# Expert stage of a two-layer transformer kernel: weights copied into fixed buffers, first layer turned round

## The chip, the cores and the metric

The kernel runs on one NeuronCore of one Trainium2 chip. The metric is the device time of one execution in microseconds (us). The kernel before takes 1864.21 us, the median of three runs (1862.91 to 1864.43). All arithmetic is in float32.

## The reference, cut to what matters

A sequence x of 2 x 1024 rows of 256 numbers passes through a cross attention, a mixture of experts, a second cross attention and a second feed-forward layer. The change is in the mixture of experts:

```python
xn = (x - mu) * rsqrt(var + eps) * gamma + beta
probs = softmax(xn @ gate_w)                 # 8 experts
w, idx = top_k(probs, 2); w = w / sum(w)     # each row goes to 2 experts
h = gelu(xn @ w1[e] + b1[e])                 # 256 -> 1024, exact gelu
out_e = h @ w2[e] + b2[e]                    # 1024 -> 256
x = sum over the 2 experts of w * out_e + residual
```

## The kernel before, in words

`route` sorts the 4096 pairs of row and expert by expert, each expert's part filled up to a multiple of 128 rows, and scatters the normalised rows into `slot_rows` in HBM. The table `tile_expert` holds the expert number of each tile of 128 slots. `expert_tiles` (line 802) then works through SLOT_TILES = 40 tiles, one after another; all 8 experts' weights already lie in SBUF in `w1` and `w2`. `tail` gathers the results and does the rest of the network.

Call the parts of tile s on TensorE (PE) as follows. T(s), `turn_rows`, line 859: two 128x128 transposes of the tile's rows. ScalarE (ACT) takes them out of PSUM with gamma and beta, `rows_out`, line 919. F(s), `first_layer`, line 866: 4 matmuls of 512 columns; the 128 rows stand still in the array (stationary) and w1 streams past (moving), at an address read from the expert table into a register. The hidden rows come out with slots on the partitions. VectorE (DVE) adds b1, `add_b1`, line 956; ACT does the Gelu, line 926. H(s), `turn_hidden`, line 877: 8 transposes bring the 1024 hidden numbers onto the partitions; ACT and DVE each copy half of them to SBUF (`hidden_out`, lines 930 and 963). S(s), `second_layer`, line 887: 8 matmuls of 256 columns with the turned hidden rows stationary and w2 moving. DVE adds b2 (`add_b2`, line 969) and SyncE's (SP) queue stores the rows.

On PE the order is written out by hand (`step`, line 897): T(s+1), H(s), F(s+1), S(s), and so on, two tiles in each turn of a hardware loop, for two sets of buffers. The other engines follow in loops of their own, tied by semaphores. SP (line 830) loads for each tile the rows, b1 and b2 spread over 128 partitions, and stores the result of two tiles earlier. Each float32 matmul shows in the trace as two records of PE and two weight loads (PEld); a transpose shows as one of each.

Of the kernel before, what the change touches and what calls it, by code (L numbers as in the profile page):

```python
# [22 lines left out]
SLOT_TILES = 2 * (TILES + E // 2)  # L23
# [778 lines left out]
def expert_tiles(nc, a, ident, ps, gamma, beta, slots, results, tile_expert, weights):  # L802
# [3 lines left out]
    with ExitStack() as ctx:  # L806
# [16 lines left out]
        block = ctx.enter_context(nc.Block())

        @block.sync
        def _(sp):
            for s in rows_loaded + b1_loaded + b2_loaded + stored:
                sp.sem_inc(s, LEAD)

            def load(s, j, store):  # L830
                e = sp.value_load(tile_expert[0:1, ds(s, 1)], min_val=0, max_val=E - 1)
# [3 lines left out]
                sp.wait_ge(h_biased, s - 1 + LEAD)  # L835
                sp.dma_start(b1r[:, j, :], a["L0_ffn_b1"][ds(e, 1), :].partition_broadcast(P)).then_inc(b1_loaded[j], 16)
                sp.wait_ge(y_biased, s - 1 + LEAD)
                sp.dma_start(b2r[:, j, :], a["L0_ffn_b2"][ds(e, 1), :].partition_broadcast(P)).then_inc(b2_loaded[j], 16)
                if store:

                    sp.dma_start(results[ds((s - 2) * P, P), :], y[:, j, :]).then_inc(stored[j], 16)

            for j in range(2):
                load(j, j, False)
            with sp.Fori(1, NT // 2) as u:
                for j in range(2):
                    load(u * 2 + j, j, True)
            for j in range(2):
                sp.wait_ge(y_biased, NT - 1 + j + LEAD)
                sp.dma_start(results[(NT - 2 + j) * P:(NT - 1 + j) * P, :], y[:, j, :]).then_inc(stored[j], 16)  # L850
            for j in range(2):
                sp.wait_ge(stored[j], NT // 2 * 16 + LEAD)

        @block.tensor
        def _(pe):
            for s in (x_turned, h_done, g_turned, y_done):
                pe.sem_inc(s, LEAD)
# [8 lines left out]
            def first_layer(s, j):  # L866
                e = pe.value_load(tile_expert[0:1, ds(s, 1)], min_val=0, max_val=E - 1)
                pe.wait_ge(x_evac, s * DC + DC + LEAD)
                pe.wait_ge(h_biased, s - 1 + LEAD)
                for nb in range(2):  # L870
                    for c in range(DC):
                        mm = nc.tensor.matmul(ps[:, HB + 2 * j + nb, :], xt[:, j, c, :],  # L872
                                              w1[:, ds(e * (DC * FF) + (c * FF + nb * 512), 512)],
                                              start=(c == 0), stop=(c == DC - 1))
                mm.then_inc(h_done, 1)

            def turn_hidden(s, j):
# [9 lines left out]
            def second_layer(s, j):
                e = pe.value_load(tile_expert[0:1, ds(s, 1)], min_val=0, max_val=E - 1)
                pe.wait_ge(g_evac_act, s + 1 + LEAD)
                pe.wait_ge(g_evac_dve, s + 1 + LEAD)  # L890
                pe.wait_ge(y_biased, s + LEAD)
                for f in range(FC):
                    mm = nc.tensor.matmul(ps[:, YB, 0:D], hid_t[:, j, f, :], w2[:, ds(e * (FC * D) + f * D, D)],  # L893
                                          start=(f == 0), stop=(f == FC - 1))
                mm.then_inc(y_done, 1)

            def step(s, j, nxt):
                if nxt:
                    turn_rows(*nxt)
                turn_hidden(s, j)  # L900
                if nxt:
                    first_layer(nxt[0], nxt[2])
                second_layer(s, j)

# [3 lines left out]
            with pe.Fori(0, NT // 2 - 1) as u:
                step(u * 2, 0, (u * 2 + 1, u, 1))
                step(u * 2 + 1, 1, (u * 2 + 2, u + 1, 0))  # L910
            step(NT - 2, 0, (NT - 1, NT // 2 - 1, 1))
            step(NT - 1, 1, None)

        @block.scalar
        def _(act):
            for s in (x_evac, h_act, g_evac_act):
                act.sem_inc(s, LEAD)

            def rows_out(s, j):
                act.wait_ge(x_turned, s + 1 + LEAD)  # L920
                act.wait_ge(h_done, s - 1 + LEAD)
# [20 lines left out]

            rows_out(0, 0)
            gelu(0, 0)
            with act.Fori(0, NT // 2 - 1) as u:
                step(u * 2, 0, (u * 2 + 1, 1))
                step(u * 2 + 1, 1, (u * 2 + 2, 0))
            step(NT - 2, 0, (NT - 1, 1))
            step(NT - 1, 1, None)

        @block.vector
        def _(dve):
            for s in (h_biased, g_evac_dve, y_biased):
                dve.sem_inc(s, LEAD)

            def add_b1(s, u, j):
                dve.wait_ge(h_done, s + 1 + LEAD)
                dve.wait_ge(b1_loaded[j], (u + 1) * 16 + LEAD)
                dve.wait_ge(g_turned, s * 2 - 2 + LEAD)
                nc.vector.tensor_tensor(hid[:, j, :].rearrange("p (b n) -> p b n", b=2), ps[:, HB + 2 * j:HB + 2 * j + 2, :],  # L960
                                        b1r[:, j, :].rearrange("p (b n) -> p b n", b=2), ALU.add).then_inc(h_biased, 1)

            def hidden_out(s, j):
                dve.wait_ge(g_turned, s * 2 + 2 + LEAD)
                dve.wait_ge(y_done, s - 1 + LEAD)
                nc.vector.tensor_copy(hid_t[:, j, 4:8, :], ps[:, TB + 1, :].rearrange("p (f q) -> p f q", f=4)
                                      ).then_inc(g_evac_dve, 1)

            def add_b2(s, u, j):
                dve.wait_ge(y_done, s + 1 + LEAD)  # L970
                dve.wait_ge(b2_loaded[j], (u + 1) * 16 + LEAD)
                dve.wait_ge(stored[j], u * 16 + LEAD)
                nc.vector.tensor_tensor(y[:, j, :], ps[:, YB, 0:D], b2r[:, j, :], ALU.add).then_inc(y_biased, 1)

            def step(s, u, j, nxt):
                hidden_out(s, j)
                if nxt:
                    add_b1(*nxt)
                add_b2(s, u, j)

            add_b1(0, 0, 0)
            with dve.Fori(0, NT // 2 - 1) as u:
                step(u * 2, u, 0, (u * 2 + 1, u, 1))
                step(u * 2 + 1, u, 1, (u * 2 + 2, u + 1, 0))
            step(NT - 2, NT // 2 - 1, 0, (NT - 1, NT // 2 - 1, 1))
            step(NT - 1, NT // 2 - 1, 1, None)

# [647 lines left out]
```

## Time and profile before

| | us |
|---|---|
| median of the three timed runs | 1864.21 |
| the profiled execution's own time | 1864.47 |
| span of its instructions | 1862.7 |
| PE busy in the span | 1630.1 (88%) |
| DVE busy | 959.9 (52%) |
| ACT busy | 759.0 (41%) |
| GpSimd (POOL) busy | 475.5 (26%) |

The span runs from the first to the last instruction of one profiled execution. Attention fills it up to about 1040 us, routing follows, the expert stage runs from about 1236 to 1587 us, and the tail takes the rest. Busy time is the sum of what an engine's instructions took, so it counts no waits. "PEclk" is the clock granted to TensorE as a share of its full 2.4 GHz: 1.00 is that level and 0.50 the lower one, 1.2 GHz. A PE record's duration holds the time to pass through the array, so records overlap; the pace is read from the starts of following records.

### The profile page before, as it was taken

Reading aid. Unit: us, or ns where it says so; the run is one execution under the profiler, and the core shown is the slowest. Engines: PE = TensorE matmul, PEld = TensorE weight load, DVE = VectorE, ACT = ScalarE, POOL = GpSimd, SP = SyncE. Lnnn points to the kernel's source line nnn. Section 1 sums busy time; section 2 is a strip of 40 time slices with the busy share of each in tenths; the row PEclk is TensorE's granted clock in tenths of the full one; section 3 lists DMA queues with packets and bytes.
Section 4 is the critical chain, followed back from the end, with each engine's and each line's share of the span. In section 5 each row is a group of like instructions: output and inputs, shape, how many; then the busy total and the mean of one; then the engine's idle time right before and its main releaser. Section 6 shows DMA issues by size and latency. Waiting matters only on the chain. (4 is left out here: it accounts for less than half of the span.)

```text
span 1862.7 us, 27328 instructions
## 1 busy us (share of the span) xinstructions
PE 1630.1 (88%) x9257; PEld 1067.7 (57%) x9258; DVE 959.9 (52%) x1778; ACT 759.0 (41%) x1430; POOL 475.5 (26%) x517
## 2 busy tenths in 40 slices
PE   1799999999999999999999972229999999478998
PEld 0466666666666666666666652216666666345566
DVE  4355556555555555555565656202222222577875
ACT  1355455545554454545544531012222222234554
POOL 1132332333333323332333321330000000653220
PEclk9999999999999999999999995569999999699999
DMA  4100000000000000000000019133333332300000
GB/s 161 31 1 13 1 12 12 12 1 12 12 1 12 12 13 1 12 13 7 7 13 4 1 36 325 38 101 102 115 102 115 104 113 88 118 21 20 23 12 23
DMA packets 66432, 84.81 MB, mean 46 GB/s; under 512 B 7532, under 2 KB 56600, under 8 KB 66328
## 3 DMA queue, kind: packets, MB, share of 16 engines
q1 hardware_dynamic: 63256, 75.02, 12.4%
q0 software_dynamic: 3072, 8.39, 1.4%
q8 instruction: 66, 1.08, 0.2%
q14 instruction: 38, 0.31, 0.1%
HBM read 66.62 MB, written 16.78 MB: 45 GB/s over the span
## 5 line engine op out<-in xcount | busy, mean ns | idle before, releaser
L590 DVE TENSOR_SCALAR_CACHE_REDUCE at_probs<-ps,at_ctx_nmx 128x1024 f32<-128x1024 f32 x256 | 318.6, 1282 | 301.6 <-PE ps L380 301.6
L357 POOL TENSOR_SCALAR at_probs<-at_probs,at_rden 128x1088 f32<-128x1088 f32 x256 | 296.7, 1172 | 164.2 <-DVE at_rden L598 164.2
L532 ACT ACTIVATE at_pt<-ps 128x512 f32<-128x512 f32 x256 | 138.9, 595 | 487.1 <-PE ps L394 487.1
L525 ACT ACTIVATE at_probs<-at_probs,at_nmx 128x1088 f32<-128x1088 f32 x256 | 306.4, 1202 | 7.2 <-DVE at_probs L590 6.8
L394 PEld LDWEIGHTS ps<-ident,at_probs 128*128 128x128 f32 x2048 | 227.2, 141 | 119.1 <-issue 66.1
L394 PE MATMUL ps<-ident,at_probs 128*128 128x128 f32 x2048 | 272.8, 276 | 2.4 <-ACT at_pt L532 2.4
L380 PE MATMUL ps<-at_k_nat,at_q_nat 64*128 64x512 f32 x1024 | 254.4, 615 | 5.8 <-issue 2.6
L415 PE MATMUL ps<-at_pt,at_v_tok 128*64 128x256 f32 x2048 | 249.1, 385 | 0.0
L415 PEld LDWEIGHTS ps<-at_pt,at_v_tok 128*64 128x64 f32 x2048 | 135.8, 136 | 95.0 <-issue 37.7
L604 DVE COPY at_pt<-ps 128x512 f32<-128x512 f32 x256 | 164.4, 684 | 48.4 <-PE ps L394 48.4
L352 POOL COPY at_probs<-at_s_ctx 128x128 f32<-128x128 f32 x128 | 37.0, 289 | 541.1 <-PE ps L400 396.0
L872 PE MATMUL ps<-ex_w,ex_xt 128*128 x320 | 149.9, 612 | 8.1 <-ACT ex_xt L923 8.0
L380 PEld LDWEIGHTS ps<-at_k_nat,at_q_nat 64*128 64x128 f32 x1024 | 88.7, 186 | 115.3 <-issue 114.4
L893 PE MATMUL ps<-ex_w,ex_hid_t 128*128 x640 | 144.8, 379 | 1.0 <-ACT ex_hid_t L933 1.0
L960 DVE TENSOR_TENSOR ex_hid<-ps,ex_b1r 128x1024 f32<-128x1024 f32 x40 | 49.0, 1224 | 186.4 <-PE ps L872 186.4
L893 PEld LDWEIGHTS ps<-ex_w,ex_hid_t 128*128 128x128 f32 x640 | 121.5, 190 | 34.4 <-issue 19.9
L430 PE MATMUL ps<-ln_t,at_w_pair 128*128 128x512 f32 x256 | 122.0, 601 | 6.2 <-DMA at_w_pair<-in_L_xattn_Wkv 4.6
L1113 POOL DMA_INDIRECT tl_got<-slot_results,moe_slot x32 | 31.2, 974 | 363.8 <-POOLq L806 355.5
L928 ACT ACTIVATE ex_hid<-ex_hid 128x1024 f32<-128x1024 f32 x40 | 42.3, 1056 | 195.3 <-DVE ex_hid L960 195.3
L872 PEld LDWEIGHTS ps<-ex_w,ex_xt 128*128 128x128 f32 x320 | 58.3, 192 | 76.2 <-issue 76.2
L133 PE MATMUL ps<-ident,ln_stage 128*128 128x128 f32 x64 | 15.7, 427 | 73.1 <-DVE ln_stage L106 73.1
L923 ACT ACTIVATE ex_xt<-ps,vecs 128x128 f32<-128x128 f32 x80 | 32.2, 453 | 112.4 <-PE ps L863 112.4
(225 smaller groups left out, 1938.8 us busy)
## 6 DMA issues: line engine op xcount, KB each, us to landing
ex_b1r<-in_L_ffn_b SPq DMA_DIRECT2D x40, 512.0 KB, 3.8
ex_w<-in_L_ffn_w SPq DMA_DIRECT2D x16, 1024.0 KB, 12.8
slot_rows<-zero SPq DMA_DIRECT2D x1, 5120.0 KB, 16.5
ex_rows<-slot_rows SPq DMA_DIRECT2D x40, 128.0 KB, 2.1
ex_b2r<-in_L_ffn_b SPq DMA_DIRECT2D x40, 128.0 KB, 2.9
slot_results<-ex_y SPq DMA_DIRECT2D x40, 128.0 KB, 2.7
at_w_pair<-in_L_xattn_Wkv SPq DMA_DIRECT2D x32, 128.0 KB, 2.4
x_sb<-in_x SPq DMA_DIRECT2D x1, 2048.0 KB, 9.0
```

The source lines that it names most:

```text
L357: nc.gpsimd.tensor_scalar(cols, cols, rden[:, g % SLOTS, h:h + 1], 1.0, ALU.mult, ALU.mult).then_inc(normed, 1)
L380: mm = nc.tensor.matmul(ps[:, 2 * h + i, :], q_nat[r, k % 2, t * P:(t + 1) * P], k_nat[r, k % 2, i * 512:i * 512 + 512], start=True, stop= ...
L394: mm = nc.tensor.transpose(ps[:, TB + i, c * P:(c + 1) * P], probs[:, m % SLOTS, at:at + P], ident[:])
L415: mm = nc.tensor.matmul(ps[DH0 * h:DH0 * h + DH0, OB, 0:2 * P], v_tok[:, k % 2, c, DH0 * h:DH0 * h + DH0], pt[:, j % 2, h, c, :], start=Fa ...
L430: mm = nc.tensor.matmul(ps[:, bank, :], w_pair[:, k % 2, 0 if kind == "q" else 1, c, :], ln_t[:, c, b * TOK + i * 512:b * TOK + i * 512 + ...
L525: nc.scalar.activation(cols, cols, ACT.Exp, bias=nmx[:, s, h:h + 1], scale=-1.0, accum_out=den[:, s, h:h + 1]).then_inc(exp_done, 1)
L532: nc.scalar.activation(pt[:, (m // 2) % 2, 0, 4 * i:4 * i + 4, (m % 2) * P:(m % 2) * P + P], ps[:, TB + i, :].rearrange("p (c q) -> p c q" ...
L590: nc.vector.tensor_scalar(probs[:, s, token_cols(h)], psf[:, 1024 * h:1024 * h + TOK], -1.0, ctx_nmx[:, t // 4, c:c + 1], ALU.mult, ALU.mi ...
L604: nc.vector.tensor_copy(pt[:, (m // 2) % 2, 1, 4 * i:4 * i + 4, (m % 2) * P:(m % 2) * P + P], ps[:, TB + i, :].rearrange("p (c q) -> p c q ...
L872: mm = nc.tensor.matmul(ps[:, HB + 2 * j + nb, :], xt[:, j, c, :], w1[:, ds(e * (DC * FF) + (c * FF + nb * 512), 512)], start=(c == 0), st ...
L893: mm = nc.tensor.matmul(ps[:, YB, 0:D], hid_t[:, j, f, :], w2[:, ds(e * (FC * D) + f * D, D)], start=(f == 0), stop=(f == FC - 1))
L960: nc.vector.tensor_tensor(hid[:, j, :].rearrange("p (b n) -> p b n", b=2), ps[:, HB + 2 * j:HB + 2 * j + 2, :], b1r[:, j, :].rearrange("p ...
```

## The change

- DVE copies the expert's w1 (2048 numbers for each partition) into the fixed buffer `w1s` ahead of each tile's F, and its w2 (2048) into `w2s` ahead of each S. There is one buffer of each: a copy waits until the matmuls that read the one before are done. PE reads no register for an address any more.
- F has w1 stationary and the rows moving: 16 matmuls of 128 columns. The hidden numbers come out on the partitions, so H, both `hidden_out` and the buffer `hid` are gone.
- `add_b1` is gone. b1 is loaded once for all experts (64 rows of 128), turned once by PE, and enters the Gelu as its bias. ACT does 8 Gelus of 128x128 from PSUM for each tile instead of one of 128x1024.
- The order on PE is F(s+1), T(s+2), S(s). SP asks for rows two tiles further ahead and loads no b1 in its loop. The second layer has two PSUM banks instead of one.
- SLOT_TILES is 39 instead of 40.

```diff
-SLOT_TILES = 2 * (TILES + E // 2)
+SLOT_TILES = 2 * TILES + E - 1
...
+            load_rows(0, 0)
+            load_rows(1, 1)
+            sp.dma_start(b1r[:], a["L0_ffn_b1"].rearrange("e (f p) -> (e f) p", p=P)).then_inc(b1_loaded, 16)
...
+            with sp.Fori(1, LAST // 2 - 1) as u:
                 for j in range(2):
-                    load(u * 2 + j, j, True)
+                    load_rows(u * 2 + 2 + j, j)
+                    load_b2(u * 2 + j, j)
+                    store(u * 2 - 2 + j, j)
...
             def first_layer(s, j):
-                e = pe.value_load(tile_expert[0:1, ds(s, 1)], min_val=0, max_val=E - 1)
+                pe.wait_ge(w1_put, s + 1 + LEAD)
                 pe.wait_ge(x_evac, s * DC + DC + LEAD)
-                pe.wait_ge(h_biased, s - 1 + LEAD)
-                for nb in range(2):
+                pe.wait_ge(h_act, (s - 1) * FC + LEAD)
+                for f in range(FC):
                     for c in range(DC):
-                        mm = nc.tensor.matmul(ps[:, HB + 2 * j + nb, :], xt[:, j, c, :],
-                                              w1[:, ds(e * (DC * FF) + (c * FF + nb * 512), 512)],
+                        mm = nc.tensor.matmul(ps[:, HB + 2 * j + f // 4, (f % 4) * P:(f % 4) * P + P],
+                                              w1s[:, c * FF + f * P:c * FF + f * P + P], xt[:, j, c, :],
                                               start=(c == 0), stop=(c == DC - 1))
...
+            def second_layer(s, j):
+                pe.wait_ge(w2_put, s + 1 + LEAD)
+                pe.wait_ge(h_act, s * FC + FC + LEAD)
+                pe.wait_ge(y_biased, s - 1 + LEAD)
                 for f in range(FC):
-                    mm = nc.tensor.matmul(ps[:, YB, 0:D], hid_t[:, j, f, :], w2[:, ds(e * (FC * D) + f * D, D)],
+                    mm = nc.tensor.matmul(ps[:, YB + j, 0:D], hid_t[:, j, f, :], w2s[:, f * D:(f + 1) * D],
...
             def step(s, j, nxt):
                 if nxt:
-                    turn_rows(*nxt)
-                turn_hidden(s, j)
-                if nxt:
                     first_layer(nxt[0], nxt[2])
+                    turn_rows(nxt[0] + 1, *nxt[3:])
                 second_layer(s, j)
...
             def gelu(s, j):
-                act.wait_ge(h_biased, s + 1 + LEAD)
-                nc.scalar.activation(hid[:, j, :], hid[:, j, :], ACT.Gelu).then_inc(h_act, 1)
...
+                e = act.value_load(tile_expert[0:1, ds(s, 1)], min_val=0, max_val=E - 1)
                 act.wait_ge(y_done, s - 1 + LEAD)
...
+                for f in range(FC):
+                    if f % 4 == 0:
+                        act.wait_ge(h_done, s * 2 + f // 4 + 1 + LEAD)
+                    nc.scalar.activation(hid_t[:, j, f, :], ps[:, HB + 2 * j + f // 4, (f % 4) * P:(f % 4) * P + P], ACT.Gelu,
+                                         bias=b1t[:, ds(e * FC + f, 1)]).then_inc(h_act, 1)
+
+            def step(s, j):
+                gelu(s, j)
+                rows_out(s + 2, j)
...
+            def put_first(s):
+                e = dve.value_load(tile_expert[0:1, ds(s, 1)], min_val=0, max_val=E - 1)
+                dve.wait_ge(h_done, s * 2 + LEAD)
+                nc.vector.tensor_copy(w1s[:, :], w1[:, ds(e * (DC * FF), DC * FF)]).then_inc(w1_put, 1)
+
+            def put_second(s):
+                e = dve.value_load(tile_expert[0:1, ds(s, 1)], min_val=0, max_val=E - 1)
+                dve.wait_ge(y_done, s + LEAD)
+                nc.vector.tensor_copy(w2s[:, :], w2[:, ds(e * (FC * D), FC * D)]).then_inc(w2_put, 1)
...
+            put_first(0)
+            put_second(0)
+            put_first(1)
+            with dve.Fori(0, LAST // 2 - 1) as u:
+                put_first(u * 2 + 2)
+                put_second(u * 2 + 1)
+                add_b2(u * 2, u, 0)
+                put_first(u * 2 + 3)
+                put_second(u * 2 + 2)
+                add_b2(u * 2 + 1, u, 1)
```

## Rows read from the trace of the kernel before

**Rows 1.** Windows: stretch, us, PE, PEld, DVE, ACT, POOL busy, PEclk, DMA share, GB/s.

```profile
200.00:400.00 200.00, 200.00 (x1308) 128.85 (x1308) 115.02 (x210) 102.03 (x205) 65.17 (x75) 1.00 0.03 9
...
1400.00:1450.00 50.00, 48.86 (x203) 33.29 (x202) 13.46 (x19) 14.09 (x24) 0.00 (x0) 1.00 0.36 111
```

**Rows 2.** Groups by line, 1236 to 1596 us: busy us, mean ns | idle before, releaser.

```profile
L872 PE MATMUL ps<-ex_w,ex_xt 128*128 x320 | 149.9, 612 | 8.1 <-ACT ex_xt L923 8.0
L893 PE MATMUL ps<-ex_w,ex_hid_t 128*128 x640 | 144.8, 379 | 1.0 <-ACT ex_hid_t L933 1.0
...
L960 DVE TENSOR_TENSOR ex_hid<-ps,ex_b1r 128x1024 f32<-128x1024 f32 x40 | 49.0, 1224 | 186.4 <-PE ps L872 186.4
L928 ACT ACTIVATE ex_hid<-ex_hid 128x1024 f32<-128x1024 f32 x40 | 42.3, 1056 | 195.3 <-DVE ex_hid L960 195.3
...
L923 ACT ACTIVATE ex_xt<-ps,vecs 128x128 f32<-128x128 f32 x80 | 32.2, 453 | 112.4 <-PE ps L863 112.4
```

**Rows 3.** Timeline of one tile in the loop: start us, us, engine, line, operation.

```profile
1402.17 0.38 PE L863 MATMUL ps<-ident,ex_rows 128*128 128x128 f32 x2
...
1402.37 0.42 DVE L973 TENSOR_TENSOR ex_y<-ps,ex_b2r 128x256 f32<-128x256 f32 x1 [2.01 <-PE ps L893]
1402.39 1.04 PE L882 MATMUL ps<-ident,ex_hid 128*128 128x128 f32 x8
...
1403.61 3.69 PE L872 MATMUL ps<-ex_w,ex_xt 128*128 x8 [0.19 <-ACT ex_xt L923]
...
1407.15 3.62 PE L893 MATMUL ps<-ex_w,ex_hid_t 128*128 x16
...
1407.56 1.22 DVE L960 TENSOR_TENSOR ex_hid<-ps,ex_b1r 128x1024 f32<-128x1024 f32 x1 [3.32 <-PE ps L872]
...
1410.60 0.38 PE L863 MATMUL ps<-ident,ex_rows 128*128 128x128 f32 x2
```

**Rows 4.** Timeline of PE in the attention, around the value projection of line 444.

```profile
110.89 1.95 PE L444 MATMUL ps<-at_w_pair,ln_t 128*128 128x128 f32 x16
112.67 1.04 PE L394 MATMUL ps<-ident,at_probs 128*128 128x128 f32 x8
```

**Rows 5.** Groups by line, whole span: the weight loads of line 444.

```profile
L444 PEld LDWEIGHTS ps<-at_w_pair,ln_t 128*128 128x128 f32 x512 | 59.6, 192 | 0.0
```

**Rows 6.** Groups by line on DVE, whole span: SBUF to SBUF operations.

```profile
L98 DVE TENSOR_TENSOR x_sb<-x_sb,h 128x4096 f32<-128x4096 f32 x1 | 4.4, 4426 | 0.0
...
L1445 DVE TENSOR_SCALAR tl_cap<-tl_cap 128x1024 f32<-128x1024 f32 x1 | 0.7, 693 | 0.0
```

**Rows 7.** Timeline, start of the expert stage.

```profile
1238.64 0.34 SPq L834 DMA_DIRECT2D ex_rows<-slot_rows  x1
...
1240.75 0.69 PE L863 MATMUL ps<-ident,ex_rows 128*128 128x128 f32 x2 [58.23 <-DMA ex_rows<-slot_rows]
...
1241.48 0.81 ACT L923 ACTIVATE ex_xt<-ps,vecs 128x128 f32<-128x128 f32 x2 [66.10 <-PE ps L863]
...
1242.43 5.77 PE L872 MATMUL ps<-ex_w,ex_xt 128*128 x8 [0.99 <-ACT ex_xt L923]
...
1248.04 0.38 PE L863 MATMUL ps<-ident,ex_rows 128*128 128x128 f32 x2
...
1255.41 3.62 PE L893 MATMUL ps<-ex_w,ex_hid_t 128*128 x16
```

**Rows 8.** Timeline, the last T and the last second layer of the stage.

```profile
1570.77 0.38 PE L863 MATMUL ps<-ident,ex_rows 128*128 128x128 f32 x2
...
1581.19 3.72 PE L893 MATMUL ps<-ex_w,ex_hid_t 128*128 x16 [1.03 <-ACT ex_hid_t L933]
```

**Rows 9.** Timeline of SP's queue between two turns of its loop.

```profile
1403.51 0.35 SPq L841 DMA_DIRECT2D slot_results<-ex_y  x1
1405.25 0.34 SPq L834 DMA_DIRECT2D ex_rows<-slot_rows  x1
```

**Rows 10.** The page's DMA issues: count, KB each, median us to landing.

```profile
ex_b1r<-in_L_ffn_b SPq DMA_DIRECT2D x40, 512.0 KB, 3.8
```

More of the change, by code:

```diff
@@ L826, in _, with load_rows, load_b2 @@
         def _(sp):
[L827 removed]
+            for s in rows_loaded + b2_loaded + stored:
                 sp.sem_inc(s, LEAD)
[L830 to L831 removed]
+            def load_rows(s, j):
                 sp.wait_ge(x_turned, s - 1 + LEAD)
                 sp.dma_start(rows[:, j, :], slots[ds(s * P, P), :]).then_inc(rows_loaded[j], 16)
[L835 to L836 removed]
+            def load_b2(s, j):
+                e = sp.value_load(tile_expert[0:1, ds(s, 1)], min_val=0, max_val=E - 1)
@@ L843, in _ @@
             for j in range(2):
-                load(j, j, False)
-            with sp.Fori(1, NT // 2) as u:
+                load_rows(2 + j, j)
+                load_b2(j, j)
+            with sp.Fori(1, LAST // 2 - 1) as u:
                 for j in range(2):
-                    load(u * 2 + j, j, True)
+                    load_rows(u * 2 + 2 + j, j)
+                    load_b2(u * 2 + j, j)
+                    store(u * 2 - 2 + j, j)
+            load_rows(LAST, 0)
+            for s in (LAST - 2, LAST - 1, LAST):
+                load_b2(s, s % 2)
+                store(s - 2, s % 2)
@@ L848, in _ @@
+            for s in (LAST - 1, LAST):
+                sp.wait_ge(y_biased, s + 1 + LEAD)
+                sp.dma_start(results[s * P:(s + 1) * P, :], y[:, s % 2, :]).then_inc(stored[s % 2], 16)
             for j in range(2):
[L849 to L852, printed above, removed]
+                sp.wait_ge(stored[j], (NT + 1 - j) // 2 * 16 + LEAD)
@@ L854, in _ @@
         @block.tensor
         def _(pe):
-            for s in (x_turned, h_done, g_turned, y_done):
+            for s in (x_turned, h_done, y_done):
                 pe.sem_inc(s, LEAD)
@@ L887, in second_layer @@
[L887 to L892, printed above, removed]
-                    mm = nc.tensor.matmul(ps[:, YB, 0:D], hid_t[:, j, f, :], w2[:, ds(e * (FC * D) + f * D, D)],
+                    if f % 4 == 3:
+                        mm.then_inc(h_done, 1)
@@ L907, in _ @@
             first_layer(0, 0)
[L908 to L912, printed above, removed]
+            turn_rows(1, 0, 1)
+            with pe.Fori(0, LAST // 2 - 1) as u:
+                step(u * 2, 0, (u * 2 + 1, u, 1, u + 1, 0))
+                step(u * 2 + 1, 1, (u * 2 + 2, u + 1, 0, u + 1, 1))
+            step(LAST - 2, 0, (LAST - 1, LAST // 2 - 1, 1, LAST // 2, 0))
+            first_layer(LAST, 0)
+            second_layer(LAST - 1, 1)
+            second_layer(LAST, 0)
         @block.scalar
         def _(act):
-            for s in (x_evac, h_act, g_evac_act):
+            for s in (x_evac, h_act):
                 act.sem_inc(s, LEAD)
@@ new lines, in step @@
+            def step(s, j):
+                gelu(s, j)
+                rows_out(s + 2, j)
+            act.wait_ge(b1_turned, 1)
+            nc.scalar.activation(b1t[:, :], ps[:, XB + 1, 0:E * FC], ACT.Copy).then_inc(b1_ready, 1)
+            act.wait_ge(b1_ready, 1)
+            rows_out(0, 0)
+            rows_out(1, 1)
+            with act.Fori(0, LAST // 2 - 1) as u:
+                step(u * 2, 0)
+                step(u * 2 + 1, 1)
+            step(LAST - 2, 0)
+            gelu(LAST - 1, 1)
@@ L951, in _ @@
+            gelu(LAST, 0)
         @block.vector
         def _(dve):
-            for s in (h_biased, g_evac_dve, y_biased):
+            for s in (w1_put, w2_put, y_biased):
                 dve.sem_inc(s, LEAD)
[L956 to L961, printed above, removed]
@@ L972, in add_b2 @@
                 dve.wait_ge(stored[j], u * 16 + LEAD)
[L973 to L986, printed above, removed]
+                nc.vector.tensor_tensor(y[:, j, :], ps[:, YB + j, 0:D], b2r[:, j, :], ALU.add).then_inc(y_biased, 1)
+            dve.wait_ge(w_loaded, 32 * E)
+            put_first(0)
[8 more added lines that the diff above has]
+                add_b2(u * 2 + 1, u, 1)
+            put_first(LAST)
+            put_second(LAST - 1)
+            add_b2(LAST - 2, LAST // 2 - 1, 0)
+            put_second(LAST)
+            add_b2(LAST - 1, LAST // 2 - 1, 1)
+            add_b2(LAST, LAST // 2, 0)
 def tail(nc, a, x_sb, ctx_t, ident, ps, vecs, tables, out):
```

54 lines of the change are left out of this document (14 added, 40 removed).

## The prediction

> **What bounds the kernel now.** I read the busy times by windows first. In the middle of the expert stage PE is busy for 48.86 of 50 us at the full granted clock, with DVE at 13.46 and ACT at 14.09 [rows 1]: the stage is bound by PE, and the other two stand idle for seven tenths of it. The groups by line say what DVE and ACT wait for: `add_b1` waits for the first layer, the Gelu for `add_b1`, 186 and 195 us in sum, while PE's own groups have hardly any idle time before them, 8.1 us before F and 1.0 before S [rows 2]. So those waits cost nothing, and a change gains only what it takes off PE. The timeline of one tile gives the bill of PE. T starts at 1402.17 and again at 1410.60: the period is 8.43 us. In it T takes 0.22 (to 1402.39), H with the wait for the rows 1.22 (to 1403.61), F 3.54 (to 1407.15), S 3.45 (to 1410.60) [rows 3]. From there the last T is 19 tiles away, at 1570.77 [rows 8]: 160.17 / 19 is 8.43 again, so both halves of the loop, and its branch, run at the same pace. The stage is 40 x 8.43 = 337 us of 1864; nothing else is touched.
>
> **The change on PE.** H goes: 1.22 us of each tile. S keeps its 8 matmuls of 256 columns, 3.45 us. T stays, 0.22 us. F has the same number of columns in all, 4 x 512 before and 16 x 128 now, but 32 weight loads instead of 8. Whether these are hidden decides the case, and the expert stage doesn't show it, because each load there lies under 256 or 512 moving columns. The attention does: line 444 is the same shape, 128x128 stationary, new for each matmul, 128 columns moving, both from SBUF. Its 16 records start at 110.89 and the next line at 112.67, thus 1.78 / 16 = 0.1116 us a record [rows 4], though each load is 192 ns long by itself [rows 5]; loads overlap each other and the matmuls. F becomes 32 x 0.1116 = 3.57 us, 0.03 more than now. The attention as a whole runs for 200 us with PE busy throughout and the clock at 1.00 [rows 1], so I expect neither code supply nor clock to break such a pace.
>
> The period becomes 3.57 + 0.22 + 3.45 = 7.24 us, 1.19 less, if PE waits for nothing. The register reads that leave PE had no idle time of their own in rows 3, so I count nothing for them; bounds 0 to 0.1 us a tile, since F takes 3.54 and S 3.45 for the same number of columns.
>
> The Trainium skill, TensorE: Matmul & The Clock Gate, Back-to-back issue gap, speaks against this: in a stream of pairs of load and matmul the spacing is set by both, at 128 columns about 81 ns where the matmul alone would take some 56. As an estimate by that ratio, 0.107 us would become 0.155 and F 5.0 us, and the change would bring nothing. The trace disagrees with its 0.1116 [rows 4].
>
> **What must stay hidden.** Count from the end of F(s+1), time 0. PE then has T(s+2) and S(s) until 3.67, F(s+2) until 7.24, T(s+3) until 7.46, then S(s+1).
> - `put_first(s+2)` is a new wait ahead of F(s+2), with everything of PE queued behind it. It can start when F(s+1) is done, and DVE starts 0.41 after that (1407.15 to 1407.56) [rows 3]. For a copy of 128x2048 from SBUF to SBUF the trace has bounds: half of the two-input 128x4096 is 2.21 us; the one-input 128x1024 of line 1445 took 0.693, and doubled that is 1.39 at most [rows 6]. I take 1.2, by line 1445, which has one input as the copy has and a fixed part that needn't be doubled. PE wakes 0.14 after (1242.29 to 1242.43) [rows 7]. Done at 1.75 against 3.67; with 2.21 at 2.76. Hidden with both.
> - `put_second(s+1)` starts after S(s), DVE 0.20 after its end (1410.60 less 8.43 against 1402.37) [rows 3]: 3.87 to 5.1, or 6.1, against 7.46. Hidden. `add_b2(s)`, 0.42, comes behind it, ends by 6.5 at the latest, and nothing waits for it before S(s+2).
> - The sum on DVE is 2 x 1.2 + 0.42 = 2.8 us of 7.24, or 4.8 with the slow copy. The register reads come on top, two for each tile. For them I have only a bound: SP's loop turns between 1403.86 and 1405.25, 1.39 us, with one read and one branch in it [rows 9].
> - ACT: `rows_out(s+2)` starts after T(s+2) and takes 0.81 for its two [rows 7], then one register read, then 8 Gelus. Line 923 is nearest, 128x128 from PSUM with operands read per partition, 453 ns alone and 0.40 in a pair [rows 2, 7]: 3.2 us; at least 1.06 (today's one Gelu), at most 3.6. From about 0.5 that ends at 0.5 + 0.8 + 1.4 + 3.6 = 6.3 at the latest, against S(s+1) at 7.46. Hidden. It has 1.1 us to spare at these upper bounds.
> - SP: rows are asked for two tiles ahead, and b1's 512 KB a tile are gone [rows 10]. T never waits.
>
> The Trainium skill, VectorE: DVE Perf Modes, Mode 2×_2P, says that an operation with one source in SBUF handles two float32 numbers a cycle and one with two sources can't. Line 1445 against line 98 agrees, 0.68 and 1.08 ns a number [rows 6]. By the one rule the copy is the 1.2 us that I take, by its absence 2.2, which would add 2 us in all, at the ends below.
>
> **The ends, as a schedule.** F(0) starts at 1242.43 now [rows 7]. It will wait for b1 as well: its load is third in SP's queue, behind two row loads, then PE turns it, ACT copies it out, and only then come T and `rows_out(0)`. The large b1 load landed in 3.8 us [rows 10], rows in 2.1 (1238.64 to 1240.75) [rows 7]; against that SP reads no register before its first load. I take 1.0 us later, bounds 0 and 2.5: 1243.4. `put_first(0)` lies beside it. F(0) runs partly at the low clock, 5.61 us (1242.43 to 1248.04) [rows 7]; I keep 5.5, to 1248.9. F(1) has no S before it to hide its copy: 0.41 + 1.2 + 0.14, start 1250.7, S(0) at 1250.7 + 3.57 + 0.22 = 1254.5 (now 1255.41 [rows 7]). From S(0) to S(36) 36 x 7.24 = 260.6, to 1515.1; S(37) 7.02 later without a T, 1522.1. S(38) needs `put_second(38)`, which starts only after S(37): 3.45 + 0.20 + 1.2 + 0.14 = 5.0, start 1527.1. Now the last S starts at 1581.19 [rows 8]. What follows it is the same in both. The difference is 54.1 us: one tile fewer 8.4, 39 tiles at 1.19 less 46.4, the ends 0.7 the other way. The profiled execution took 1864.47, so it would take 1810.4; the median of the runs is 0.26 lower: 1810.
>
> **Rivals.** *The weight loads of F aren't hidden* (this ends on the other side). If each of the 32 cost its full 192 ns [rows 5], F would be 6.1 us, the period 9.8, and 39 x 9.8 = 383 against 337: 46 us slower, 1910. It turns slower when the period passes 337.2 / 39 = 8.65, that is, at 0.156 us a record. For it: a load is longer than the 128 columns it must hide under. Against it: line 444, at 0.1116. The same rival in a lesser form, 0.155, is about 1864. Together 5%.
>
> *DVE becomes the bound.* With slow copies and 1.39 us for each register read, its chain is 4.84 + 2.8 = 7.6 us a tile, 0.4 over: 37 x 0.4 and 2 for the ends, 1826. With slow copies alone 1812. For it: nothing in the trace shows a read's cost on DVE, and put_first, put_second and add_b2 wait in one file. Against it: line 1445. 7%.
>
> *A stall at each turn of PE's loop.* Its body grows from 68 to 100 records, and 128-column records drain the queue ahead of the branch faster. At 0.46 us (a third of SP's 1.39) to 1.39 a turn and 18 turns: 8 to 25 us back, 1818 to 1835. For it: SP's gap [rows 9]. Against it: the period is 8.43 in both halves of the loop [rows 3, 8], and S still stands before the branch. 8%.
>
> **How the numbers follow.** The forecast has 80%, with a range of its own of 1805 to 1816 (the start's bounds, slow copies, 0.1 us a tile either way). Rivals that end above: 5, 7 and 8%. I give 1804 to 1826 as the range, which takes in DVE's case and half of the loop's and leaves out about 12%. A change under 0.2%, 3.7 us, is no change here. Faster by more 0.95, within 0.01, slower 0.04.
>
> **What would show it.** The starts of T should lie 7.24 us apart, with PE busy nearly throughout. F's 32 records should take 3.57 us: over 5 and the first rival holds. The copies should take about 1.2 us each, and PE's idle time before F and S owing to DVE should be there only at F(1) and S(38). If the period is over 7.3, the name of what PE waits for tells the rival: DVE w1s or w2s, ACT's Gelu, or issue at every second tile. The forecast is wrong if the gain is outside 48 to 60 us.

## The result

The changed kernel takes 1810.14 us, the median of four runs (1804.94 to 1816.8), against 1863.56 for the kernel before (four runs, 1862.62 to 1864.43): a ratio of 0.9716, 95% interval 0.9699 to 0.9732. The prediction was 1810. Its own profiled execution took 1812.1 us, with a span of 1810.3. All medians here and below leave out two slow executions with a lower mean granted clock, one of the kernel before (1915.25 us at 0.907) and one of e6 (2204.67 us at 0.74).

The windows come first, as before. The columns are the stretch, its length, PE, PEld, DVE, ACT and POOL busy, PEclk, DMA share and GB/s, here in the middle of the expert stage of the changed kernel:

```profile
1400.00:1450.00 50.00, 50.00 (x347) 47.14 (x346) 19.09 (x21) 24.69 (x73) 0.00 (x0) 1.00 0.19 55
```

PE was busy for 48.86 of 50 us [rows 1] and now is throughout, at the same full clock. DVE goes from 13.5 to 19.1 with the copies, ACT from 14.1 to 24.7 with eight Gelus a tile, and both still stand idle for half of the time or more. PEld is at 47.1: the many loads of F lie almost wholly under the matmuls.

The groups by line of the stage, which answer to [rows 2] (busy us, mean ns | idle before and its releaser):

```profile
L883 PE MATMUL ps<-ex_xt,ex_w1s 128*128 128x128 f32 x1248 | 147.5, 277 | 2.5 <-DVE ex_w1s L963 1.4 <-ACT ex_xt L927 1.2
...
L894 PE MATMUL ps<-ex_w2s,ex_hid_t 128*128 128x256 f32 x624 | 141.3, 380 | 1.4 <-DVE ex_w2s L968 1.4
...
L936 ACT ACTIVATE ex_hid_t<-ps,ex_b1t 128x128 f32<-128x128 f32 x312 | 84.9, 382 | 5.5 <-PE ps L883 3.1
L968 DVE COPY ex_w2s<-ex_w 128x2048 f32 x39 | 47.8, 1227 | 96.0 <-PE ps L894 96.0
...
L936 ACT ACT_TABLE_LOAD x18 | 23.1, 1283 | 5.8 <-issue 5.8
```

Over 39 tiles PE waited 1.4 us for the copy of w1 and 1.4 for that of w2: one wait each, at F(1) and at the last S. The copies are 1.227 us long. There are 18 table loads on ACT, one in each turn of its loop; they lie in its idle time, and PE waits for none of them in this kernel.

The timeline of one tile, which answers to [rows 3]; line 874 is T, 894 S, 883 F:

```profile
1401.40 0.38 PE L874 MATMUL ps<-ident,ex_rows 128*128 128x128 f32 x2
...
1401.62 3.62 PE L894 MATMUL ps<-ex_w2s,ex_hid_t 128*128 128x256 f32 x16
1401.71 1.23 DVE L963 COPY ex_w1s<-ex_w 128x2048 f32 x1 [2.01 <-PE ps L883]
1401.92 0.81 ACT L927 ACTIVATE ex_xt<-ps,vecs 128x128 f32<-128x128 f32 x2 [2.65 <-PE ps L874]
...
1402.83 2.17 ACT L936 ACTIVATE ex_hid_t<-ps,ex_b1t 128x128 f32<-128x128 f32 x8
...
1405.08 3.73 PE L883 MATMUL ps<-ex_xt,ex_w1s 128*128 128x128 f32 x32
1405.38 1.23 DVE L968 COPY ex_w2s<-ex_w 128x2048 f32 x1 [2.45 <-PE ps L894]
1406.53 0.41 DVE L974 TENSOR_TENSOR ex_y<-ps,ex_b2r 128x256 f32<-128x256 f32 x1
...
1408.65 0.38 PE L874 MATMUL ps<-ident,ex_rows 128*128 128x128 f32 x2
```

T to T is 7.25 us. F runs from 1405.08 to 1408.65, 32 records in 3.57 us, 0.1116 each. The copy of w1 is done at 1402.94, 2.1 us before F asks for it.

The start and the end of the stage, which answer to [rows 7, 8]:

```profile
1240.31 1.80 SPq L846 DMA_DIRECT2D ex_b1r<-in_L_ffn_b  x1
...
1243.61 0.36 PE L905 MATMUL ps<-ident,ex_b1r 64*128 64x64 f32 x1 [59.37 <-DMA ex_b1r<-in_L_ffn_b]
...
1243.90 0.69 PE L874 MATMUL ps<-ident,ex_rows 128*128 128x128 f32 x2
...
1245.74 5.47 PE L883 MATMUL ps<-ex_xt,ex_w1s 128*128 128x128 f32 x32 [1.15 <-ACT ex_xt L927]
...
1251.05 0.38 PE L874 MATMUL ps<-ident,ex_rows 128*128 128x128 f32 x2
...
1252.83 3.83 PE L883 MATMUL ps<-ex_xt,ex_w1s 128*128 128x128 f32 x32 [1.40 <-DVE ex_w1s L963]
...
1524.57 3.62 PE L894 MATMUL ps<-ex_w2s,ex_hid_t 128*128 128x256 f32 x16
...
1529.61 3.72 PE L894 MATMUL ps<-ex_w2s,ex_hid_t 128*128 128x256 f32 x16 [1.43 <-DVE ex_w2s L968]
```

The first matmul waits for b1, whose issue alone holds SP for 1.80 us in this profile. (The same issue takes 1.61 us in e1 below and 0.57 us in e2 to e6.) The last S starts 5.04 after the one before it, since nothing covers its copy.

### The profile page after: what moved, and what is told of

It is laid out like the page before. It is cut to its first block and busy times, and to the rows that moved or that the text cites. A ratio compares the mean times of both kernels' runs of the same rounds, so it can differ in the third digit from the quotient of the medians.

```text
span 1810.3 us, 28535 instructions
## 1 busy us (share of the span) xinstructions
PE 1583.7 (87%) x9848; PEld 1110.3 (61%) x9848; DVE 975.5 (54%) x1776; ACT 803.2 (44%) x1679; POOL 475.2 (26%) x517
## 5 line engine op out<-in xcount | busy, mean ns | idle before, releaser
L883 PEld LDWEIGHTS ps<-ex_xt,ex_w1s 128*128 128x128 f32 x1248 | 147.0, 194 | 5.1 <-issue 3.2
L883 PE MATMUL ps<-ex_xt,ex_w1s 128*128 128x128 f32 x1248 | 147.5, 277 | 2.5 <-DVE ex_w1s L963 1.4
L894 PE MATMUL ps<-ex_w2s,ex_hid_t 128*128 128x256 f32 x624 | 141.3, 380 | 1.4 <-DVE ex_w2s L968 1.4
L894 PEld LDWEIGHTS ps<-ex_w2s,ex_hid_t 128*128 128x128 f32 x624 | 115.6, 190 | 15.8 <-DVE ex_w2s L968 1.8
L963 DVE COPY ex_w1s<-ex_w 128x2048 f32 x39 | 47.8, 1227 | 132.8 <-PE ps L883 85.2
L968 DVE COPY ex_w2s<-ex_w 128x2048 f32 x39 | 47.8, 1227 | 96.0 <-PE ps L894 96.0
L936 ACT ACTIVATE ex_hid_t<-ps,ex_b1t 128x128 f32<-128x128 f32 x312 | 84.9, 382 | 5.5 <-PE ps L883 3.1
```

The costliest lines, as they stand in the source:

```text
L883: mm = nc.tensor.matmul(ps[:, HB + 2 * j + f // 4, (f % 4) * P:(f % 4) * P + P], w1s[:, c * FF + f * P:c * FF + f * P + P], xt[:, j, c, :] ...
L894: mm = nc.tensor.matmul(ps[:, YB + j, 0:D], hid_t[:, j, f, :], w2s[:, f * D:(f + 1) * D], start=(f == 0), stop=(f == FC - 1))
L936: nc.scalar.activation(hid_t[:, j, f, :], ps[:, HB + 2 * j + f // 4, (f % 4) * P:(f % 4) * P + P], ACT.Gelu, bias=b1t[:, ds(e * FC + f, 1) ...
```

## The experiments

The runs of the changed kernel lie up to 12 us apart, and a change of 2 us can't be read from them. So the stage itself is compared here: from the start of the last scatter into `slot_rows` (line 657 on POOL) to the start of the last S, in each kernel's profile. Its first part, from the scatter to the second T, holds waits for DMA and the rise of the clock, and differs by itself: 17.49 us in the changed kernel, 16.84 to 17.64 in e1 to e6. From T(1) to the last S the changed kernel and e1 both take 278.56 us, so small differences are better read from there.

| kernel | last scatter | last S | stage, us | median us | ratio to before, interval |
|---|---|---|---|---|---|
| before | 1231.84 | 1581.19 | 349.35 | 1863.56 | |
| changed | 1233.56 | 1529.61 | 296.05 | 1810.14 | 0.9716 (0.9699 to 0.9732) |
| e1, the same again | 1232.48 | 1528.68 | 296.20 | 1809.55 | 0.9701 (0.9678 to 0.9725) |
| e2, T right before F | 1231.73 | 1580.02 | 348.29 | 1864.5 | 1.0005 (0.9992 to 1.0018) |
| e3, F the old way round | 1232.07 | 1522.29 | 290.22 | 1801.91 | 0.967 (0.9653 to 0.9688) |
| e4, `put_first` 4.5 us | 1232.80 | 1583.42 | 350.62 | 1864.95 | 1.0002 (0.9991 to 1.0013) |
| e5, both copies 2.29 us | 1233.00 | 1532.23 | 299.23 | 1811.78 | 0.9717 (0.9703 to 0.9731) |
| e6, w2 in place | 1232.04 | 1525.85 | 293.81 | 1808.38 | 0.9713 (0.9696 to 0.9731) |
| e7, two buffers, b1 early | 1232.25 | 1524.64 | 292.39 | 1804.18 | 0.9683 (0.967 to 0.9695) |
| e8, two w1 buffers, w2 in place | 1232.83 | 1524.19 | 291.36 | 1804.46 | 0.9679 (0.9666 to 0.9691) |

(In e6 to e8 the trace joins the last two S; the last starts 3.45 after the first of the two. The kernel before had a median of 1863.40 in the group of e1 to e4 and 1864.77 in that of e5 to e8.)

**e1, the changed kernel again.** No edit.

> The changed kernel once more, unchanged, as the control of this group. The starts of T lie 7.24 us apart. Both theories of the spread expect 1805 to 1817 us. If the spread of the runs (1804.9 to 1816.8, against 1862.6 to 1864.4 of the kernel before) is made in the expert stage, the time between the last scatter into slot_rows and the last S differs from the 296.0 us of the first profile; if it is made elsewhere, that stretch is within 0.3 us of 296.0 and the attention or the tail differs.

Stage 296.20 against 296.05; the four runs 1804.77 to 1811.4. By this pair the spread isn't made in the stage. Of the two other places, the attention differs by up to 1.7 us between profiles (its last addition to x starts at 1110.42 in the kernel before, at 1112.10 in the changed one and at 1111.16 here), and the rest comes from the tail, shown below.

**e2, T back to its old place.** All else stays as changed.

```diff
-                    first_layer(nxt[0], nxt[2])
-                    turn_rows(nxt[0] + 1, *nxt[3:])
+                    turn_rows(*nxt)
+                    first_layer(nxt[0], nxt[2])
...
```

> PE's order put back to T(s+1), F(s+1), S(s), all else as in the changed kernel. Theory: before, H lay between T and F and covered the way of the rows through ACT; without H that way is bare. T to the start of rows_out 0.52, its two 0.81, PE awake 0.14: F starts 1.47 us after T instead of 0.22, 1.25 more for each of 38 tiles, 47.5 us, and ACT's table load makes S late by 0.2 in every second tile, 4 more: 1857 to 1862 us. Rival: the removal of H pays by itself and the order of T is a detail: within 5 us of the changed kernel, 1810.

The whole gain is gone: 1864.5, ratio 1.0005, though H, `add_b1` and one tile are still away. The stage is 52.2 us longer than the changed kernel's; 51.5 were expected in sum. The median lies 2.5 us above the 1857 to 1862 that were stated; the profiled execution, at 1861.14, lies inside. The group of F, and one tile, in its trace:

```profile
L883 PE MATMUL ps<-ex_xt,ex_w1s 128*128 128x128 f32 x1248 | 151.4, 280 | 42.3 <-ACT ex_xt L927 38.8 <-issue 2.0 <-DVE ex_w1s L963 1.5
```

```profile
1401.69 3.62 PE L894 MATMUL ps<-ex_w2s,ex_hid_t 128*128 128x256 f32 x16
...
1405.14 0.38 PE L874 MATMUL ps<-ident,ex_rows 128*128 128x128 f32 x2
...
1405.66 0.81 ACT L927 ACTIVATE ex_xt<-ps,vecs 128x128 f32<-128x128 f32 x2 [5.49 <-PE ps L874]
...
1406.60 3.83 PE L883 MATMUL ps<-ex_xt,ex_w1s 128*128 128x128 f32 x32 [1.07 <-ACT ex_xt L927]
```

F starts 1.46 after T instead of 0.22, and 38.8 us of idle time before F carry the name of `rows_out`. H had been the cover of this way through ACT. Two tiles take 17.37 us here (T at 1396.56, 1405.14, 1413.93 and 1422.51), 8.69 a tile against 8.43 before the change: without the move of T the rest of the edit costs 0.26 us a tile, and only the tile that is gone makes up for it. That the sum of 51.5 fits so well is in part luck: it left out that F itself takes 3.67 instead of 3.57 us behind its wait, and the start of the stage, last scatter to F(0), came out 0.9 us shorter (11.26 against 12.18).

**e3, F the old way round.** Rows stationary, 512 columns of `w1s` moving; the hidden numbers then lie the wrong way for S.

```diff
-                for f in range(FC):
+                for nb in range(2):
                     for c in range(DC):
-                        mm = nc.tensor.matmul(ps[:, HB + 2 * j + f // 4, (f % 4) * P:(f % 4) * P + P],
-                                              w1s[:, c * FF + f * P:c * FF + f * P + P], xt[:, j, c, :],
+                        mm = nc.tensor.matmul(ps[:, HB + 2 * j + nb, :], xt[:, j, c, :],
+                                              w1s[:, c * FF + nb * 512:c * FF + nb * 512 + 512],
```

> F alone put back to rows stationary and 512 columns of w1s moving (the hidden numbers then come out turned the wrong way for what follows, so the output isn't the reference's). Theory: the turned first layer costs PE 0.03 to 0.13 us a tile and all of the gain is H's removal, so 1 to 5 us less than the changed kernel, F at 3.44 to 3.54 us. Rival: the 24 more weight loads of F cost something that the pace of the records hides (0.3 us a tile or more): 12 us less or more.

The timeline of PE, F(1) behind its wait and F(2) without one:

```profile
1250.73 3.70 PE L883 MATMUL ps<-ex_w1s,ex_xt 128*128 128x512 f32 x8 [1.40 <-DVE ex_w1s L962]
1254.27 0.38 PE L874 MATMUL ps<-ident,ex_rows 128*128 128x128 f32 x2
...
1257.94 3.60 PE L883 MATMUL ps<-ex_w1s,ex_xt 128*128 128x512 f32 x8
1261.38 0.38 PE L874 MATMUL ps<-ident,ex_rows 128*128 128x128 f32 x2
```

F takes 3.44 us instead of 3.57, the period is 7.10, and the stage is 5.8 us shorter, just over the 5 that I had allowed and half of the rival's 12; 5.2 of it lie between T(1) and the last S. Behind a wait F takes 3.54 (1250.73 to 1254.27). Turning the first layer costs 0.13 us a tile; H, which it makes needless, was 1.22.

**e4, `put_first` of 4.5 us.** The copy of w1 as a two-input maximum of w1 with itself, behind another such one into a scratch buffer.

```diff
-                nc.vector.tensor_copy(w1s[:, :], w1[:, ds(e * (DC * FF), DC * FF)]).then_inc(w1_put, 1)
+                nc.vector.tensor_tensor(scratch[:, :], w1[:, 0:DC * FF], w1[:, 0:DC * FF], ALU.max)
+                nc.vector.tensor_tensor(w1s[:, :], w1[:, ds(e * (DC * FF), DC * FF)], w1[:, ds(e * (DC * FF), DC * FF)], ALU.max).then_inc(w1_put, 1)
```

> put_first made about 4.5 us long: the copy of w1 as a two-input maximum of w1 with itself, and one more like it into a scratch buffer ahead of it. Theory: put_first is hidden until 0.31 + C + 0.14 passes the 3.67 us of T and S. With C = 4.5 F starts 4.95 us after the end of the F before, 1.28 late, in each of 37 tiles, and F(1) 3.3 late: 50 us more than the changed kernel, 1861, period 8.52. Rival: DVE's copies aren't what F waits for, or PE works ahead: less than 10 us more.

```profile
1402.97 3.83 PE L884 MATMUL ps<-ex_xt,ex_w1s 128*128 128x128 f32 x32 [1.09 <-DVE ex_w1s L965]
...
1406.64 0.38 PE L875 MATMUL ps<-ident,ex_rows 128*128 128x128 f32 x2
...
1406.84 2.29 DVE L964 TENSOR_TENSOR ex_scratch<-ex_w 128x2048 f32<-128x2048 f32 x1 [2.63 <-PE ps L884]
...
1409.05 2.28 DVE L965 TENSOR_TENSOR ex_w1s<-ex_w 128x2048 f32 x1
1409.57 2.18 ACT L937 ACTIVATE ex_hid_t<-ps,ex_b1t 128x128 f32<-128x128 f32 x8
...
1411.58 0.59 PE L884 MATMUL ps<-ex_xt,ex_w1s 128*128 128x128 f32 x3 [1.10 <-ACT ex_hid_t L937]
```

(The view ends at 1412, so it shows only the first 3 of that F's 32 records.)

54.6 us more in the stage (50 expected), ratio 1.0002: a long enough copy gives the whole gain back. DVE starts 0.20 behind F and not 0.31, its two operations take 4.49, F starts 0.25 after they end at 1411.33, not 0.14, and takes 3.67 instead of 3.57 (1402.97 to 1406.64). The sum is 8.61, the measured period 8.60, instead of the 8.52 expected. That is 3 us in 37 tiles; most of the rest is F(1), which takes 5.29 us (1255.11 to 1260.40) after 4.55 us of idle time. In every second tile the profile names ACT's Gelu as the releaser of F (23.4 us in all, against 21.4 for the copy). The Gelu isn't the cause: F(s) waits only for the Gelus of tile s-2, those named belong to tile s-1 and their eight end after F has started (1409.57 to 1411.75 against 1411.58), and F starts 0.23 to 0.25 after the copy's end whichever is named. F comes late only by what passes T and S.

**e5, both copies of 2.29 us.**

```diff
-                nc.vector.tensor_copy(w1s[:, :], w1[:, ds(e * (DC * FF), DC * FF)]).then_inc(w1_put, 1)
+                nc.vector.tensor_tensor(w1s[:, :], w1[:, ds(e * (DC * FF), DC * FF)], w1[:, ds(e * (DC * FF), DC * FF)], ALU.max).then_inc(w1_put, 1)
```

(and the same for w2)

> Both copies made as two-input maxima of the weights with themselves, about 2.29 us instead of 1.23 each. Times of the stage are read from the start of the last scatter into slot_rows to the start of the last S: 296.0 and 296.2 us for the changed kernel in its two profiles. Theory: 0.31 + 2.29 + 0.14 = 2.74 is under the 3.67 us of T and S, so the period stays 7.245; only F(1) and the last S, whose copies nothing covers, come 1.06 us later each: 298.2 us. Rival of the prediction: with the register reads on top DVE becomes the bound, 0.4 us a tile, 15 us more, 311 us.

The period stays at 7.25 (T at 1395.71, 1402.95 and 1410.20), so DVE isn't the bound with copies almost twice as long: the rival of the prediction falls. The stage is 299.2, 1.0 more than expected. The timeline shows where 1.4 were lost (0.4 came back ahead of T(1)):

```profile
1252.98 5.24 PE L883 MATMUL ps<-ex_xt,ex_w1s 128*128 128x128 f32 x32 [2.46 <-DVE ex_w1s L963]
```

F(1) takes 5.07 us to the next T at 1258.05, instead of 3.67 in the changed kernel. The windows (columns as above) give the clock:

```profile
1250.00:1262.00 12.00, 9.54 (x58) 8.90 (x57) 4.58 (x2) 7.25 (x21) 0.00 (x0) 0.86 0.11 33
```

The granted clock is 0.86 there, so a part of F(1) ran at the lower of its two levels, after PE had stood idle for 2.46 us. The changed kernel has 1.40 us of idle time at this place and F(1) at its full pace. The last S, behind 2.49 us of idle time, does the same: its records take 5.41 us at a granted clock of 0.68, against 3.72 us in the changed kernel behind 1.43 us. The length of the idle time alone doesn't tell: in the kernel before, H(0) followed on 2.37 us, and from its start to S(0) at 1255.41 the clock was 1.00.

```profile
1250.79 1.06 PE L882 MATMUL ps<-ident,ex_hid 128*128 128x128 f32 x8 [2.37 <-ACT ex_hid L928]
```

**e6, w2 in place.** S reads w2 at an address from a register again; its copy is gone.

```diff
-                pe.wait_ge(w2_put, s + 1 + LEAD)
+                e = pe.value_load(tile_expert[0:1, ds(s, 1)], min_val=0, max_val=E - 1)
...
-                    mm = nc.tensor.matmul(ps[:, YB + j, 0:D], hid_t[:, j, f, :], w2s[:, f * D:(f + 1) * D],
+                    mm = nc.tensor.matmul(ps[:, YB + j, 0:D], hid_t[:, j, f, :], w2[:, ds(e * (FC * D) + f * D, D)],
```

> S reads w2 where it lies, at an address from a register as before the change; the copy of w2 and its wait are gone, all else as in the changed kernel. Theory: the copy of w2 buys PE nothing and costs only the wait of the last S, 1.6 us (5.05 instead of 3.45 between the last two S): stage 294.5 us, period 7.245, total 1.6 us under the changed kernel's. Rival: the register read on PE shows between T and S, up to 0.1 us a tile: 298 us.

```profile
1399.23 0.38 PE L874 MATMUL ps<-ident,ex_rows 128*128 128x128 f32 x2
...
1399.45 3.62 PE L894 MATMUL ps<-ex_w,ex_hid_t 128*128 x16
...
1402.91 3.73 PE L883 MATMUL ps<-ex_xt,ex_w1s 128*128 128x128 f32 x32
...
1406.48 0.38 PE L874 MATMUL ps<-ident,ex_rows 128*128 128x128 f32 x2
```

The period is 7.25 again and S still starts 0.22 after T: the register read on PE costs nothing here, and the copy of w2 buys nothing. The stage is 2.2 us shorter, 1.6 of it at the last S, as expected; the other 0.6 lie ahead of T(1), where this edit changes nothing that PE waits for. The total can't show this: the median is 1.8 us lower (1808.38), but the five runs lie between 1806.29 and 1814.66, for the reason that the tail gives below. The like for w1, which is stationary now, wasn't tried; what its copy is worth against w1 read in place stays open.

**e7 and e8, cover for the three bare waits.** Both load b1 in the routing stage and double `w1s`; e7 doubles `w2s` as well, and `add_b2` moves ahead of `put_second` on DVE; e8 reads w2 in place. The cut shows the part on w1.

```diff
-        w1s, w2s = sb("w1s", [P, DC * FF]), sb("w2s", [P, FC * D])
+        w1s, w2s = sb("w1s", [P, 2, DC * FF]), sb("w2s", [P, 2, FC * D])
...
-                dve.wait_ge(h_done, s * 2 + LEAD)
-                nc.vector.tensor_copy(w1s[:, :], w1[:, ds(e * (DC * FF), DC * FF)]).then_inc(w1_put, 1)
+                dve.wait_ge(h_done, s * 2 - 2 + LEAD)
+                nc.vector.tensor_copy(w1s[:, j, :], w1[:, ds(e * (DC * FF), DC * FF)]).then_inc(w1_put, 1)
```

> w1s and w2s doubled, so that each copy is made a tile earlier, and b1 loaded in the routing stage behind the experts' weights. Theory: F(1) no longer waits for its copy (1.4 us), the last S no longer (1.6 us), and T(0) no longer waits for b1 (2.0 us): 5.0 us less, part of the 2.0 lost again since more of F(0) runs at the low clock: stage 291 to 292 us, total some 4.5 us under the changed kernel's. Rival: these waits lie beside others (rows, the clock's rise), and less than 2 us comes back.

> w1s doubled, w2 read in place without any copy, b1 loaded early. Theory: as e7, 291 to 292 us for the stage, since the copy of w2 buys nothing; DVE has 1.2 us less to do in each tile. Rival: as in e6, the register read on PE costs up to 0.1 us a tile, 295 us.

The start of the stage in e7 and in e8:

```profile
1240.07 0.69 PE L872 MATMUL ps<-ident,ex_rows 128*128 128x128 f32 x2 [1.47 <-DMA ex_rows<-slot_rows]
1241.76 6.45 PE L881 MATMUL ps<-ex_xt,ex_w1s 128*128 128x128 f32 x32 [1.00 <-DVE ex_w1s L960]
1248.05 0.38 PE L872 MATMUL ps<-ident,ex_rows 128*128 128x128 f32 x2
1249.41 3.83 PE L881 MATMUL ps<-ex_xt,ex_w1s 128*128 128x128 f32 x32 [0.98 <-ACT ex_xt L924]
```

```profile
1240.74 0.69 PE L872 MATMUL ps<-ident,ex_rows 128*128 128x128 f32 x2 [1.56 <-DMA ex_rows<-slot_rows]
1242.43 5.23 PE L881 MATMUL ps<-ex_xt,ex_w1s 128*128 128x128 f32 x32 [1.00 <-DVE ex_w1s L960]
1247.50 0.38 PE L872 MATMUL ps<-ident,ex_rows 128*128 128x128 f32 x2
```

Stages of 292.4 and 291.4, 3.7 and 4.7 less than the changed kernel; 291 to 292 was expected, which e7 misses by 0.4. F(1) still waits 0.98 us, now for ACT's rows: a wait took the place of another there, so 1.4 didn't come back whole. From T(1) to the last S both need the same, 276.6 and 276.7 us, 1.9 under the changed kernel where the theory had 3.0; the 1.0 between them is F(0), 6.29 us in the one and 5.07 in the other. The medians are 1804.2 and 1804.5, 5 to 6 under the changed kernel and e1, and the intervals of their ratios touch its interval or miss it by little. Their stages are shorter than those of both kernels; by the totals alone the lead over the changed kernel isn't established.

**Where the spread comes from.** From the last S to the end the same code of the tail took 280.7 us in the changed kernel, 276.9 in e7 and 286.4 in e8. The windows of each from 1545 to 1605 (columns as above), first the changed kernel, then e7, then e8:

```profile
1545.00:1605.00 60.00, 33.91 (x147) 20.76 (x148) 39.16 (x75) 16.02 (x25) 31.19 (x36) 0.74 0.22 71
```

```profile
1545.00:1605.00 60.00, 37.49 (x168) 22.83 (x168) 37.56 (x69) 17.05 (x26) 31.78 (x26) 0.78 0.22 70
```

```profile
1545.00:1605.00 60.00, 40.05 (x152) 23.18 (x152) 37.22 (x68) 16.60 (x26) 29.07 (x25) 0.68 0.20 66
```

The mean granted clock is 0.74, 0.78 and 0.68. e8 has fewer PE records in the stretch than e7, 152 against 168, and spends more busy time on them, 40.05 against 37.49. In the 100 us that follow, the clock is 0.94, 0.98 and 0.90. The order of the clocks is the order of the tails. All ten profiles bear this out. Counted from the last S, the granted clock from 20 to 80 us and from 80 to 180 us is 0.77 or 0.78 and 0.93 in seven of them, whose tails take 279.4 to 281.5 us. The two short tails, e3 (276.4) and e7 (276.9), have 0.78 and 0.98; the long one, e8, has 0.67 and 0.91. The executions without a trace show only their mean: of the changed kernel's, the slowest (1816.8) has 0.943 and the fastest (1804.94) 0.951. The tail's PE is on and off (some 34 to 40 of 60 us busy here), and how often it is at the lower level differs between executions. The kernel before varied little in its first four runs (1862.6 to 1864.4), but over 18 runs in the group of e1 to e4 it took 1860.2 to 1866.4, so a part of that calm was the small number. What sets the pattern of one execution stays open.

## Why the prediction was right, and where it wasn't

The schedule of the prediction, step by step; each time is a difference in the profile of the changed kernel.

| step | predicted | measured |
|---|---|---|
| weight loads of F hidden, us a record | 0.1116 | 0.1116 |
| F, T, S | 3.57, 0.22, 3.45 | 3.57, 0.22, 3.46 |
| period | 7.24 | 7.25 |
| copy of 128x2048 | 1.2 | 1.227 |
| DVE starts behind F, behind S | 0.41, 0.20 | 0.31, 0.30 |
| ACT's eight Gelus | 3.2 | 2.17 |
| table load on ACT, every second tile | not counted | 1.28 |
| F(0) later, counted from the last scatter | 1.0 | 1.6 (12.18 against 10.59) |
| F(0) to T(1) | 5.5 | 5.31 |
| T(1) to F(1) | 1.75 | 1.78 |
| S(0) to S(37) | 267.6 | 267.85 |
| S(37) to S(38) | 5.0 | 5.04 |
| gain in the stage | 54.1 | 53.3 |

The step that carried it was to price F by line 444 of the attention [rows 4, 5] and not by the length of a load. The expert stage could have shown the same, though the prediction says that it doesn't: the two records of T, each with a load and 128 columns, take 0.22 us there [rows 3]. The first rival, loads laid bare, fell with the first trace: 32 records in 3.57 us. By the Trainium skill, TensorE: Matmul & The Clock Gate, Back-to-back issue gap, a stream with a load for each 128 columns would, as an estimate from its 81 and 56 ns, be some 1.45 times slower than the matmuls alone; this trace disagrees, at 0.1116 us a record where the 512-column record of e3, 3.44 / 8 = 0.43 us, is four times 0.1075. The rival of DVE fell by e5, the rival of a stall at each turn by the even period. The Trainium skill, VectorE: DVE Perf Modes, Mode 2×_2P, lets both read ports serve one tensor only where there is no second one; the trace agrees: 1.227 us with one source, 2.29 in e5 with two.

Of the 53.3 us in the stage, the tile that is gone is one period, 8.4, and 39 tiles at 1.185 less are 46.2; the ends cost 1.3. This split is read from the periods: no run changes the number of tiles, b1's loads or the second PSUM bank of the second layer by itself.

Four things in it were not right.

- *The start.* F(0) was put 1.0 us late, and in this profile it is 1.6. The step took b1's wait as a matter of its place in the queue; here its issue alone took 1.80 us where a row load takes about 0.35. But this issue takes 1.61 us in e1 and 0.57 in e2 to e6, and F(0) comes 1.5 and 0.5 to 1.0 later there. So the 1.0 lies within what the same start does from one execution to the next, and why the issue is sometimes long is open. All of it lies inside the stated bounds of 0 to 2.5.
- *ACT.* The list of what must stay hidden has no table load, and there is one of 1.28 us in every second tile. It stayed hidden: the Gelus are 1.0 us shorter than was taken, and in the tile with the load they end 5.1 us after F (1394.16 to 1399.26); the prediction had 6.3 at the latest and S at 7.46.
- *The credit.* The gain was booked as H's 1.22 us, and T's move was given no price beyond "T never waits". e2 shows that the removal of H pays only together with that move: without it the way of the rows through ACT, 1.46 us from T to F, stands where H stood, and the whole gain is lost. The rows for this were there: T to F with the 0.81 of `rows_out` between [rows 3, 7]. What the move alone would bring, with H still there, was not run. Also, F's difference of 0.03 is two terms. Turning F costs 0.13 (e3: 3.44 against 3.57), and 0.10 of the 3.54 in the kernel before is most likely not a register read, as the bounds had supposed, but what F takes longer when it starts after a wait (there of 0.19 us): in e2 and e4, which have no register read on PE, F after a wait is 3.67, and in the changed kernel F without one is 3.57; in e3, with the 512 columns of the kernel before and no register read, it is 3.54 and 3.44. And in e6 the register read ahead of S costs nothing.
- *The range.* The forecast's own range of 1805 to 1816 was reasoned from the stage's unknowns. The stage hardly varies in two profiles of the same code (296.05 and 296.20); the runs do, by 1804.8 to 1816.8, most of it by the tail's clock as far as the profiles show. The prediction had said that nothing else is touched, which held for the code and not for the time. That the median fell on 1810.14 is closer than the working deserved, and luck: the profiled execution, which the sum was made for, took 1812.1 instead of 1810.4, with 0.8 us less gained in the stage, 1.7 more ahead of it and 0.8 less in the tail.

## What to carry to other kernels

When a step on the bounding engine is taken out, ask what ran under it on the others; that becomes bare unless something is moved into its place, and here the removal without the move gained nothing. Price a new shape by the pace of the same shape elsewhere in the trace, start to start, and not by the length of a single record. Where a stage's edit is a few us and a later stage runs at a clock that varies, compare the stage from event to event and not the totals.

## What the runs showed of the hardware that was not expected

- A float32 matmul with 128 columns and a new stationary operand each time keeps the pace of one with 512 columns to 4% (0.1116 against 0.1075 us for 128 columns), in bursts of 32 records, tile after tile.
- F at the full clock took 0.1 us longer where it started after a wait of 1 us or more (3.67 against 3.57 in e2, e4, e7 and the changed kernel; 3.54 against 3.44 in e3).
- F(1) after 2.46 us of idle time ran partly at the lower clock in e5 (5.07 instead of 3.67 us), after 1.40 us in the changed kernel it did not. The last S of e5 after 2.49 us did, H(0) of the kernel before after 2.37 us did not.
- The table load for the Gelu, 1.28 us, stands in each turn of ACT's loop: 18 loads, 23.1 us, all hidden in the changed kernel. The kernel before has one, and its first Gelu stands ahead of the loop; no run separates this from the other changes on ACT.
- The same tail took 276.4 (e3) to 286.4 us (e8), and the long and the short ones stand out by their clock. The issue of the same load of b1 took 0.57 to 1.80 us.
